# A four-stage token block: rows of work reordered on VectorE, one rounding pass on GpSimd

## The diff under test

In stage 2, at the end of each block but the last, the mean square and the finish of the second row tile move ahead of the weight pieces 1 to 3, and the context piece of block 0 moves behind them. In stages 3 and 4, GpSimd instead of VectorE rounds the quantised tile (for tiles from 2 on), after its context rounding; ScalarE normalises before the third Silu and scales for the context after it; VectorE takes the row maximum right after the first half's maximum, ahead of the clip, and does statistics and the two residual sums at the end of a step. Before, the clip stood ahead of the third product too, but without the maximum ahead of it.

```diff
@@ stage 2, end of a block, VectorE
             threshold(b)
             round_piece(b, 0)
+            mean_square(BT * b + 1)
             reach(BT * b)
+            finish(BT * b + 1)
+            normalise(b, 3)
+            round_piece(b, 1)
+            reach(BT * b + 1)
             if b == 0:
                 context_exponent(QUANTISED[b][1][0])
                 context_magic(QUANTISED[b][1][0])
                 context_rounded(QUANTISED[b][1][0])
-            find_below(b, 1)
-            mean_square(BT * b + 1)
-            find_above(b, 1)
-            finish(BT * b + 1)
-            normalise(b, 3)
-            round_piece(b, 2)
-            reach(BT * b + 1)
-            find_below(b, 3)
+            find_below(b, 2)
             mean_square(BT * b + 2)
-            find_above(b, 3)
+            find_above(b, 2)
             finish(BT * b + 2)
+            round_piece(b, 3)
             round_piece(b, 4)
             reach(BT * b + 2)
@@ stages 3 and 4, GpSimd
                 pool.tensor_tensor(q3[:], u[:], magic[:], ALU.subtract).then_inc(q3_done, 1)
+            if has(t, looped, 1) and (looped or t > 0):
+                n = t + 1
+                pool.wait_ge(xq32_done, n + 1)
+                at_least(pool, t4_mm, n, looped)
+                pool.tensor_tensor(xq[:], xq32[:], const[:, 4:5].broadcast_to([P, D]), ALU.subtract).then_inc(xq_done, 1)
@@ ScalarE
             if last1:
                 copy_hidden(t - 1, 0)
+            if next1:
+                normalise(t + 1, looped)
+            if now:
+                silu(t, 2, looped)
             if next3:
                 scale_for_context(t + 3, looped)
-            if now:
-                silu(t, 2, looped)
             if next2 and (looped or t > 0):
                 copy_for_context(t + 2)
             if last1 and not shared:
                 copy_hidden(t - 1, 1)
-            if next1:
-                normalise(t + 1, looped)
             if now:
                 silu(t, 3, looped)
@@ VectorE
-            stats1 = next1 and (looped or t > 0)
-            if stats1:
-                dve.wait_ge(x3_done, n + 1)
-                dve.wait_ge(var_done, n)
             if now:
                 hidden(t, 0, looped)
-            if stats1:
-                dve.bn_stats(stats[:], tile_of(n)).then_inc(stats_done, 1)
-            if last1:
...
-                dve.tensor_tensor(down_scale[:], h_abs[:, 3:4], down_gate[:], ALU.mult).then_inc(down_scale_done, 1)
-            if stats1:
-                dve.bn_aggr(mean_var[:], stats[:]).then_inc(var_done, 1)
             if now:
                 hidden(t, 1, looped)
                 largest(t, 0)
-            if next1 and not looped and t == 0:
+            if next1:
                 largest_entry(n)
             if next3:
                 clip(t + 3)
...
             if now:
                 hidden(t, 2, looped)
-            if next1 and (looped or t > 0):
-                largest_entry(n)
             if now:
                 hidden(t, 3, looped)
             if next1:
                 operand_scales(n, looped)
-                if looped or t > 0:
-                    whole_numbers(n)
...
+            if has(t, looped, 2):
+                add_context(t + 2)
+                dve.wait_ge(x3_done, t + 3)
+                dve.wait_ge(var_done, t + 2)
             if last1 and (looped or t < NT):
                 add_expert(t - 1)
-            if has(t, looped, 2) and (looped or t >= 0):
-                add_context(t + 2)
+            if has(t, looped, 2):
+                dve.bn_stats(stats[:], tile_of(t + 2)).then_inc(stats_done, 1)
+                dve.wait_ge(stats_done, t + 3)
+                dve.wait_ge(shift_done, t + 2)
+            if now:
+                at_least(dve, x4_done, t, looped)
+                dve.tensor_tensor(down_scale[:], h_abs[:, 3:4], down_gate[:], ALU.mult).then_inc(down_scale_done, 1)
+            if has(t, looped, 2):
+                dve.bn_aggr(mean_var[:], stats[:]).then_inc(var_done, 1)
```

More of the change, by code:

```diff
@@ L799, in stage2 @@
             LOADS += [("round", b, p) for p in range(1)]
+            LOADS += [("round", b, 1)]
             LOADS += [("quantise", CONTEXT, p) for p in QUANTISED[b][1]] if b == 0 else []
-            LOADS += [("round", b, 1)]
             for p in range(2, ROUNDS_BELOW[b]):
@@ L1919, in whole_numbers @@
             dve.wait_ge(xq32_done, n + 1)
-            if not isinstance(n, int) or n > 0:
-                dve.wait_ge(t4_mm, n)
             dve.tensor_scalar(xq[:], xq32[:], -INT_MAGIC, None, ALU.add).then_inc(xq_done, 1)
@@ L1963, in step @@
             n = t + 1
-            stats1 = next1 and (looped or t > 0)
-            if stats1:
-                dve.wait_ge(x3_done, n + 1)
-                dve.wait_ge(var_done, n)
             if now:
                 hidden(t, 0, looped)
-            if stats1:
-                dve.bn_stats(stats[:], tile_of(n)).then_inc(stats_done, 1)
-            if last1:
-                at_least(dve, x4_done, t - 1, looped)
-                if stats1:
-                    dve.wait_ge(stats_done, n + 1)
-                    dve.wait_ge(shift_done, n)
-                dve.tensor_tensor(down_scale[:], h_abs[:, 3:4], down_gate[:], ALU.mult).then_inc(down_scale_done, 1)
-            if stats1:
-                dve.bn_aggr(mean_var[:], stats[:]).then_inc(var_done, 1)
             if now:
@@ L2001, in step @@
                 dve.wait_ge(h_abs_step, 5 * t + 2)
-                dve.tensor_tensor(h_abs[:, 2:3], h_abs[:, 0:1], h_abs[:, 1:2], ALU.max).then_inc(h_abs_step, 1)
+                dve.tensor_scalar(h_abs[:, 2:3], h_abs[:, 0:1], h_abs[:, 1:2], 1 / 127, ALU.max, ALU.mult)\
+                    .then_inc(h_abs_step, 1)
                 dve.wait_ge(h_abs_step, 5 * t + 3)
                 at_least(dve, down_scale_done, t, looped)
-                dve.tensor_scalar(h_abs[:, 3:4], h_abs[:, 2:3], 1 / 127, Q_EPS, ALU.mult, ALU.add).then_inc(h_abs_step, 1)
+                dve.tensor_scalar(h_abs[:, 3:4], h_abs[:, 2:3], Q_EPS, None, ALU.add).then_inc(h_abs_step, 1)
                 dve.wait_ge(h_abs_step, 5 * t + 4)
```

## What the kernel has to compute

```python
x = x + tanh(g_xattn[0]) * experts(layernorm(x), token_ids, ctx)          # stage 1
x = x + tanh(g_ffn[0])   * fp4_ffn(layernorm(x))                          # stage 2, ends in y / rms(y)
x = x + tanh(g_xattn[1]) * fp8_product(layernorm(x), ctx, bias)           # stage 3
x = x + tanh(g_ffn[1])   * ternary_ffn(layernorm(x))                      # stage 4

def fp8_product(x, w, b):      # both operands rounded to fp8, scale from the maximum of the whole tensor
    return qdq(x) @ qdq(w) + b

def ternary_ffn(x):            # I = 2048
    gate, up = silu(qlinear(x, w_gate)), qlinear(x, w_up)
    return qlinear(gate * up, w_down)

def qlinear(x, w):             # per-row 8-bit integers times weights in {-1, 0, 1}
    wq, ws = clip(round(w / (mean|w| + eps)), -1, 1), mean|w| + eps
    s = max|x| / 127 + eps     # of each row
    return clip(round(x / s), -128, 127) @ wq.T * s * ws
```

## Where the time went without the edit

| | |
|---|---|
| time, median of 3 runs | 752.06 us (751.64 to 752.77) |
| the profiled execution's own time / its span | 751.93 us / 750.2 us |
| busy over the span: PE, DVE, ACT, POOL | 645.8, 592.5, 483.0, 327.3 us |
| busy between 600 and 700 us: PE, DVE, ACT, POOL | 94.50, 88.47, 78.31, 46.97 us |
| DVE product of the hidden activations, L1874, x64 | 749 ns each |
| ACT Silu of one chunk, L1644, x64 | 677 ns each |
| DVE clip, three passes L1894, L1896, L1899 | 417, 427, 428 ns each |
| DVE rounding of the quantised tile, L1922 | 1064 ns each |

### One profiled run, no edit

One profiled execution on the slowest core, in us unless ns is written; L12 is line 12 of the kernel. 1 busy time (PEld: TensorE's weight loads), 2 busy tenths in 40 slices (PEclk: granted clock), 3 DMA queues, 4 the chain that ended last, 5 costly groups with the idle time before them and its releaser, 6 DMA issues. The chain is left out here.

```text
span 750.2 us, 11620 instructions
## 1 busy us (share of the span) xinstructions
PE 645.8 (86%) x3448; PEld 296.9 (40%) x3448; DVE 592.5 (79%) x1089; ACT 483.0 (64%) x725; POOL 327.3 (44%) x450
## 2 busy tenths in 40 slices
PE   0599999937999789978998899837899999999997
PEld 0245554413334334433444344312344444444443
DVE  7888888626785978697778888966888888888874
ACT  5388877704985478647854685114677877868873
POOL 3556676413543146522761377123453453553310
PEclk9999999977999999999999999978999999999999
DMA  6555975128955520354026310010000000000000
GB/s 252 175 150 170 290 207 129 58 102 251 222 169 169 177 105 28 95 190 165 1 84 194 88 56 29 1 53 3 1 15 15 28 14 28 14 14 28 16 28 30
DMA packets 23655, 72.07 MB, mean 96 GB/s; under 512 B 3000, under 2 KB 4024, under 8 KB 22968
## 3 DMA queue, kind: packets, MB, share of 16 engines
q1 hardware_dynamic: 18712, 57.32, 23.9%
q0 software_dynamic: 4896, 14.16, 6.9%
HBM read 62.29 MB, written 9.18 MB: 95 GB/s over the span
## 5 line engine op out<-in xcount | busy, mean ns | idle before, releaser
L1109 PE MATMUL s_ps_gu<-s_xt,gu 128*128 128x512 f16 x352 | 135.7, 386 | 8.6 <-ACT s_ps_gu L998 3.3
L1110 PE MATMUL s_ps_gu<-s_xt,gu 128*128 128x512 f16 x352 | 135.0, 384 | 0.0
L1150 PE MATMUL s_ps_gu<-down_hi,s_hh 128*128 128x512 bf16 x176 | 67.5, 384 | 12.8 <-DVE resid L1341 12.2
L1237 DVE TENSOR_TENSOR s_ps_gu<-s_ps_gu,gu_ratio 128x1024 f32<-128x1024 f32 x44 | 54.1, 1229 | 29.7 <-PE s_ps_gu L1110 29.7
L998 ACT ACTIVATE s_ps_gu<-s_ps_gu,gu_ratio 128x512 f32<-128x512 f32 x88 | 58.1, 660 | 19.4 <-PE s_ps_gu L1110 19.3
L1761 PE MATMUL s_ps_g<-tern,s_xqt 128*128 128x512 fp8e4 x256 | 66.5, 383 | 1.2 <-ACT s_xqt L1686 0.8
L1151 PE MATMUL s_ps_gu<-down_lo,s_hh 128*128 128x512 bf16 x176 | 67.4, 383 | 0.0
L1152 PE MATMUL s_ps_gu<-down_hi,s_hl 128*128 128x512 bf16 x176 | 67.2, 382 | 0.0
L1761 PE MATMUL s_ps_u<-tern,s_xqt 128*128 128x512 fp8e4 x256 | 66.5, 383 | 0.0
L1109 PEld LDWEIGHTS s_ps_gu<-s_xt,gu 128*128 128x128 bf16 x352 | 34.5, 98 | 76.3 <-ACT s_ps_gu L1003 17.9
L921 POOL CAST s_hh<-s_h 128x512 bf16<-128x512 f32 x44 | 40.3, 915 | 50.9 <-DVE s_h L1245 50.8
(11 more groups left out here) (281 smaller groups left out, 1551.4 us busy)
## 6 DMA issues: line engine op xcount, KB each, us to landing
stage<-staged SPq DMA_DIRECT2D x52, 512.0 KB, 3.9
s_last_slot<-staged SPq DMA_DIRECT2D x12, 512.0 KB, 3.7
tern<-packed SPq DMA_DIRECT2D x11, 512.0 KB
stage<-ctx_t SPq DMA_DIRECT2D x4, 1024.0 KB, 10.0
out<-resid SPq DMA_DIRECT2D x16, 256.0 KB, 2.1
resid<-x SPq DMA_DIRECT2D x3, 1024.0 KB, 11.5
resid<-rows_after_experts POOLq DMA_DIRECT2D x3, 1024.0 KB, 13.8
tern<-packed SPq DMA_DIRECT2D x8, 352.0 KB
```

Of the source, the lines that this page charges most:

```text
L1109: pe.matmul(bank, core.gu[:, cols], x_hi, start=(k == 0), stop=False, skip_group_check=True)
L1110: return pe.matmul(bank, core.gu[:, cols], x_lo, start=False, stop=True, skip_group_check=True)
L1150: pe.matmul(ps_y[t % 2], h_hi, core.down_hi[:, cols], start=(f == 0), stop=False)
L1237: dve.tensor_tensor(ps_gu[:, f % BANKS], ps_gu[:, f % BANKS], ratio, ALU.mult).then_inc(scaled_by_dve, 1)
```

## Forecast, written ahead of the run

No engine is full in stages three and four; a ring through all engines was to set the period. 752.1 + 10.5 (loop) - 1.5 (last tiles) - 2.5 (stage two) = 758.6 us; predicted 758.5, range 751.5 to 764.5.

## Measured

Slower: a run takes 0.64% more time than it did.

The changed kernel takes 757.53 us (median of 4 runs, 755.36 to 758.19) against 752.06 us before: ratio 1.0064, 95% interval 1.0052 to 1.0076, so it is slower by 5.5 us. The profiled execution took 755.36 us with a span of 753.6 us; it is the fastest of the four, so its trace has to account for 3.4 us of span only. Its mean granted TensorE clock was 0.971, that of the three others, 1.6 to 2.8 us longer, 0.962 to 0.965; where these spend the difference, no trace shows.

A forecast was written before the change was run, and what follows sets the result against it.

The forecast's parts named there:

- the loop: Stages three and four over token tiles: eleven iterations or so pay the longer period, +10.5 us.
- the last tiles: End of stages three and four: the last two or three tiles, without context rounding ahead, win back about 1.5 us.
- stage two: Second row tile finished ahead of rounding: TensorE's 12.2 us of waiting for finished tiles shrink, 2.5 us gained.
- TensorE's wait for the quantised tile: Stages three and four: TensorE waits in nearly every iteration, 11.0 us in all; the change goes for this.
- a ring through all engines: Stages three and four: the new order closes it once per tile, about 14.8 us, 0.95 us over the present period.
- GpSimd's deviation chain: Stages three and four, between VectorE's statistics and ScalarE's normalising: counted at 3.49 us, from 610.83 to 614.32.
- The pass on the quantised tile: GpSimd in stages three and four, rounding after the context tile's two passes: counted at 1.3 us.
- the way from the transposes through VectorE's statistics: Stages three and four: 1.29 us to the context product's end, then 2.4 us of VectorE passes.
- The period before: Loop of stages three and four in the old kernel: transposes of the quantised tile repeat every 13.86 us.
- The rival: Stages three and four: GpSimd reaches the quantised tile in time, 738 us in all; chance of any faster result 0.17.

## Looking back

### Why the prediction was right, and where a term was off

The prediction was 758.5 us; 757.53 us were measured. Direction and mechanism held. That the size came out so close is in part luck. The forecast added 10.5 us for the loop and took off 1.5 for the last tiles and 2.5 for stage two: 6.5 us. The traces show 6.4 for the loop's eleven steady periods, 1.0 taken off behind them, 3.0 taken off in stage two, and 1.0 added ahead of the steady periods, 0.9 of it in stages that the change leaves alone: 3.4 us. The other 2.1 us of the 5.5 are nearly all the distance from the profiled execution to the median of the four; no trace shows where they are spent.

**The main cause held.** The change was to take away TensorE's wait for the quantised tile. The prediction said that the new order closes a ring through all engines instead: context product, residual sum and statistics on VectorE, deviation on GpSimd, normalising and then context scaling on ScalarE, clip on VectorE, and on GpSimd the context tile's two passes ahead of the quantised tile's. The trace shows this ring: one turn adds up to 14.21 us, link by link, and TensorE's wait rose from 11.0 to 19.7 us. With GpSimd's two roundings exchanged and nothing else, the kernel took 744.2 us, 13.3 us less. With the clip and the scaling ahead of it put back in front, it took 738.33 us. So the measured loss is the order in which one ring's links stand, and it is paid once per tile: 14.32 us on average against 13.74.

**Terms of the ring were mis-sized.** The ring was forecast at 14.8 us, 0.95 us over the period before; it measured 14.32, 0.58 us over it. The term furthest off is GpSimd's deviation chain, taken at 3.49 us from the kernel before. In the new order it takes 2.78 to 2.86 us. It had been read beside the clip, where its last three small passes took 0.43, 0.38 and 0.38 us; beside other work they take 0.19 each. The pass on the quantised tile was taken as long as its neighbours, 1.3 us; it takes 1.04. Against that, the way from the transposes through VectorE's statistics was 4.07 us where 3.7 was counted. The period before was read from one turn of 13.86 us, while the mean is 13.74. Instead of 10.5 us the eleven periods cost 6.4.

**The last tiles won little.** The prediction gave them 1.5 us back, as no context rounding stands ahead of theirs; it named no row for that size. The two periods after the fourteenth tile took 25.06 us against 25.24: 0.2 us. Before the change TensorE did not wait for those tiles either, so there was next to nothing to win. The span ended another 0.8 us earlier behind the last tile; from its transposes to the last sum into the residual the time was not shorter, so this is not the change's doing by anything the traces show.

**Stage two gained about what was counted.** Of TensorE's 12.2 us of waiting for finished tiles, 2.5 us were counted as gain. With stage two's part alone the kernel took 749.76 us, 2.0 us under the kernel before; in the traces of the kernels with that part the stage is 2.0 to 3.0 us shorter. Most of the wait moved and did not vanish: in block 0, 5.06 us of waiting for a finished tile turned into 4.43 us of waiting for ScalarE's copy of the transposed rows.

**The rival did not happen, and its time was there to be had.** The way to end not slower was that GpSimd reaches the quantised tile in time, at 738 us. The changed kernel did not; with the clip ahead it did, at 738.33 us.

That the pass moved to GpSimd was neither needed for the loss nor enough for it. With the pass back on VectorE, and the new orders kept, the kernel took 758.39 us, since VectorE's order then closed a ring of 14.54 us. With the pass on GpSimd and the clip ahead, it took the 738.33 us. The move with all the old orders was not run.

### What to carry to other kernels

In a software pipeline with engines that each run in order, draw the ring: start at one operation, follow each engine's written order and each wait until the same operation of the next tile, and add up. The longest ring is the period, and a pass moved off a busy engine gains nothing if its new place stands behind a late link. Take each term from where it ran undisturbed; a term read beside other work may carry a stretch that the new order leaves behind.

### What the runs showed of the hardware

GpSimd's small passes take twice as long beside some of VectorE's work. The timeline before, of VectorE's clip and GpSimd's deviation:

```profile
612.97 0.43 POOL L709 TENSOR_TENSOR s_rs<-s_work,s_guess 128x1 f32<-128x1 f32 x1
...
613.38 0.43 DVE L1896 TENSOR_SCALAR s_magic<-s_u 128x512 int32<-128x512 int32 x1
613.47 0.38 POOL L1608 TENSOR_TENSOR s_work<-s_mean_var,s_rs 128x1 f32<-128x1 f32 x1
```

and after, where a reduction runs on VectorE beside the deviation instead:

```profile
590.75 0.75 DVE L1995 TENSOR_SCALAR s_hq<-s_h,s_h_abs 128x1024 f32<-128x1024 f32 x1
590.85 1.78 POOL L1633 TENSOR_TENSOR resid<-resid,s_bias  x1
...
597.07 0.19 POOL L709 TENSOR_TENSOR s_rs<-s_work,s_guess 128x1 f32<-128x1 f32 x1
...
597.34 0.19 POOL L1607 TENSOR_TENSOR s_work<-s_mean_var,s_rs 128x1 f32<-128x1 f32 x1
...
597.52 1.22 DVE L1883 TENSOR_REDUCE s_h_abs<-s_h 128x1 f32<-128x1024 f32 x1
...
605.04 1.84 DVE L1995 TENSOR_SCALAR s_hq<-s_h,s_h_abs 128x1024 f32<-128x1024 f32 x1
605.07 1.27 POOL L1633 TENSOR_TENSOR resid<-resid,s_bias  x1
```

The same 128x1 passes take 0.38 and 0.43 us beside the `tensor_scalar` passes of the clip and 0.19 us in the changed order. The one at 613.47 us ends 0.04 us after the clip's pass beside it. The opposite happens too: VectorE's `tensor_scalar` on 128x1024, 0.75 us elsewhere, took 1.84 us beside GpSimd's pass at 605.07 us. At 590.75 us it took its 0.75 us, and it was GpSimd's pass that took 1.78 us instead of 1.27. The Trainium skill, page "SBUF — State Buffer", section "Who interferes with whom", says that VectorE and GpSimd share one pair of ports, that a `tensor_scalar` in a two-port mode holds it for its whole length, that whoever issues first blocks the other, and that a `tensor_reduce` does not contend on this chip. The rows agree on the passes that are lengthened: 0.38 against 0.19 us on GpSimd's side, 1.84 against 0.75 us on VectorE's, and 0.19 us beside the reduction. On who blocks whom they are not plain: VectorE's pass started ahead of GpSimd's both times, by 0.10 us where GpSimd's was lengthened and by 0.03 us where its own was. No run here removed one side to show the sharing by itself.
